# A convolution of shifted stacks: the pointwise products joined and split by type, their loads released in parts

## The chip, the cores and the metric

One Trainium2 chip; the kernel uses one core. The metric is the device time in microseconds from launch to end. TensorE (PE) multiplies, VectorE (DVE), ScalarE (ACT) and GpSimd (POOL) compute elementwise, and SyncE (SP) issues all the DMAs.

## The reference

There are two layers, of which the change touches mostly the first.

```python
# x: (8, 128, 128, 128), float32
s = concat([x shifted up, down, left, right, x], axis=1)     # 5*C channels
y = conv1x1_dw(s, w1) + conv3x3_dw(s, w2, dilation=8) + conv3x3_dw(s, w3, dilation=12)
x1 = conv1x1(y, w4) + x                                      # 5*C -> C
# second layer, on x1:
o = silu(conv3x3_dw(einsum(x1, lin1_w)))
s = o @ fc_in;  y1, y2 = mamba2(s), flip(mamba2(flip(s)))    # two scans, 64 states
o = batchnorm((y1 + y2) @ fc_out)
out = sigmoid(einsum(o, conv4_w) + conv4_b) * x1 + x1
```

Inside `mamba2` the gated result is normed: `y * rsqrt(mean(y*y) + 1e-5) * norm_w`.

## The kernel before

The program has three stages.

**Stage A** makes the five stacks, one channel after the other (128 of them). The dilated depthwise convolutions are products with banded matrices, in fp16 parts (a high and a low one of each operand), scaled by `WSCALE`. TensorE fills four PSUM banks with the four shifted stacks of half the batches (L1262), then the centre stack (L1275), the other half, and the edge columns (L1291). VectorE (L974) and ScalarE (L758) evict the shifted stacks; ScalarE evicts the centre stack (L762, three pieces) as f32 into `y4`. VectorE also prepares the next channel: `centre_taps` (L952 to L957) and `split` (L964, L966), which make the low parts. SyncE's order is written out in the loop over channels: `load_channel(c + 2)` (x planes L474, taps L479), then `store_channel(c)`: two half stores (L486), the edges (L491) and the centre stack (L494). It waits in order, so a store that isn't ready holds the loads behind it. GpSimd has nothing to do in stage A but wait for `a_end`.

**Stage B** runs over 8 batches of 32 tiles; a tile is four image rows of 128 columns (512 elements a partition). The function `run` calls each engine's `step(t, g)`: `t` is the tile of the first half (pointwise convolution and second-layer convolution), `g` that of the scan of the batch before. Batch 0 has only `t`, batches 1 to 7 have both, and a last batch has only `g`. In a step SyncE loads, stores and waits in the order of the code: the scan's input for two tiles on (`load_s4`), x1's store (L545, after `x1_done`), seven loads for the next tile but one (`load_y`, L517 to L522: stacks 0 and 1 in pieces, since their rows are shifted; stacks 2 and 3; centre; x), then y and s. All loads of a tile count on one semaphore, `y_loaded`, and both users wait for all seven. GpSimd's `correct` (L669, L672) adds edge terms and writes the end columns of stacks 2 and 3. TensorE's `pointwise` comes in two parts (part 0: centre L1313 and stack 0 L1314; part 1: stack 1 L1316, stacks 2 and 3 in pairs of 508 and 4 columns, L1318 to L1321). VectorE's `take_conv` (L1010) adds the bias and x: `x1_done`. VectorE's convolution taps are L1033, and L1038 their last sum.

In the scan half, `gated` on GpSimd (L698, L701) makes `yz`, ScalarE squares it (L839), VectorE's `norm` sums the squares (L1140) and adds an epsilon (L1142), GpSimd's `normed` raises to the power −0.5 (L706) and multiplies (L708), and TensorE transposes the result (L1455). `carried_part` (L1128) releases the second half of `inputs` (L1361) of the next step; L1096 is the next product after `norm` on VectorE.

**Stage C** multiplies, gates and stores the result. The change doesn't touch it.

Of the kernel before, what the change touches and what calls it, by code (L numbers as in the profile page):

```python
# [12 lines left out]
P = 128  # L13
# [28 lines left out]
WSCALE = 1024.0  # L42

# [64 lines left out]
def program(nc, a):  # L108
    with ExitStack() as ctx:
# [85 lines left out]
        cbias = sb("cbias", [P, 1])  # L195
        half = sb("minus_half", [P, M * 2])
# [49 lines left out]
        ed = [wk([P, B, NE]) for k in range(2)]  # L246

# [3 lines left out]
        yt = [arena[:, 18 * T + k * 7 * T:18 * T + k * 7 * T + 5 * T].rearrange("p (s t) -> p s t", t=T) for k in range(2)]  # L251
        xt = [arena[:, 18 * T + k * 7 * T + 5 * T:18 * T + k * 7 * T + 6 * T] for k in range(2)]
# [192 lines left out]
        def _(sp):  # L445
# [42 lines left out]
            def store_rest(ch):  # L488
# [3 lines left out]
                sp.wait_ge(out_act, ch.count(7))  # L492
                sp.sem_inc(passed, 1)
                sp.dma_start(s4_c[ch.c], y4[ch.slot].rearrange("p b w -> p (b w)")).then_inc(ya_stored[ch.slot], 16)  # L494
# [18 lines left out]

            def load_y(n):

                for s, to, fr in ((0, 0, W), (1, W, 0)):
                    sp.dma_start(yt[n.slot][:, s, to:to + 3 * W], st_t[n.b, :, s, n.i, fr:fr + 3 * W]).then_inc(y_loaded[n.slot], 16)  # L517
                for s, to, fr in ((0, 3 * W, 0), (1, 0, 3 * W)):
                    sp.dma_start(yt[n.slot][:, s, to:to + W], st_t[n.b, :, s, n.i, fr:fr + W]).then_inc(y_loaded[n.slot], 16)
                sp.dma_start(yt[n.slot][:, 2:4, :], st_t[n.b, :, 2:4, n.i, :]).then_inc(y_loaded[n.slot], 16)  # L520
                sp.dma_start(yt[n.slot][:, 4, :].rearrange("p (r w) -> p r w", w=W), s4_t[n.b, :, :, n.i, :]).then_inc(y_loaded[n.slot], 16)
                sp.dma_start(xt[n.slot], x_d[n.b, :, bass.ds(n.i * T, T)]).then_inc(y_loaded[n.slot], 16)  # L522
# [15 lines left out]
            def step(t, g):  # L538
                if g and not (g.known and g.c > NT - 3):
                    load_s4(g.back(-2))  # L540
                u = t and t.on(1)
                if u:
# [3 lines left out]
                if t and (not t.known or t.c < NT):  # L546
                    load_y(t.next(1))
# [85 lines left out]
        def _(pool):  # L633
# [978 lines left out]
```

## Time and profile before

| | us |
|---|---|
| median of 3 runs | 6567.02 (6566.49 to 6568.94) |
| the profiled execution | 6578.6 |
| its span | 6576.9 |
| mean granted TensorE clock | 0.936 of full speed |

| engine | busy us | share of the span |
|---|---|---|
| TensorE | 5765.0 | 88% |
| VectorE | 4580.8 | 70% |
| ScalarE | 3554.8 | 54% |
| GpSimd | 2384.6 | 36% |

The shares are means over stages with different limits, so one reads them by stretch: stage A ends near 1,404 us, batch 0 near 1,830, and each batch after it takes 532 us. A product's duration contains its fill; the distance from one start to the next is what a stream of them costs. An f32 product is recorded as two.

### The profile page before, as it was taken

To read this page: it belongs to the slowest core of one execution; us is meant where nothing else is said; L and a number is where in the kernel's file an instruction comes from. 1 tells how busy PE (TensorE), PEld (TensorE's weight loads), DVE (VectorE), ACT (ScalarE), POOL (GpSimd) and SP (SyncE) were. 2 spreads that over 40 slices of the span, in tenths; PEclk is the share of its full clock that TensorE was granted. 3 is DMA by queue.
4 is the path that set the end of the run, shared out by engine and by line. 5 is a ranking of instruction groups with operands and counts; after the bars stand their busy time and mean duration, and the time that the engine had idled before them with its cause. 6 is when DMAs were issued, how large, how long until landed. Compare 5 with 4: busy or idle time off the path is not lost.

```text
span 6576.9 us, 242737 instructions
## 1 busy us (share of the span) xinstructions
PE 5765.0 (88%) x89252; PEld 3189.0 (48%) x89252; DVE 4580.8 (70%) x8970; ACT 3554.8 (54%) x5626; POOL 2384.6 (36%) x3353
## 2 busy tenths in 40 slices
PE   8999999976679969969969988996996997998666
PEld 4444444432246646646646655664664664554222
DVE  4555555535569969969978986996996997776433
ACT  4555555533256646646656655664664664443555
POOL 0000000000046636636646655664663663554000
PEclk9999999988789989989989998998998998999888
DMA  7999999977646646646646655664664664665999
GB/s 281 334 334 335 332 336 336 333 262 167 154 140 184 181 123 183 187 120 188 184 122 183 183 160 145 186 185 125 184 184 120 183 182 144 183 181 166 388 426 411
DMA packets 851837, 1435.81 MB, mean 218 GB/s; under 512 B 106384, under 2 KB 550640, under 8 KB 792944
## 3 DMA queue, kind: packets, MB, share of 16 engines
q1 hardware_dynamic: 851440, 1430.90, 68.3%
q8 instruction: 203, 3.33, 0.2%
q14 instruction: 194, 1.59, 0.1%
HBM read 865.37 MB, written 565.19 MB: 218 GB/s over the span
## 4 chain that ended last, share of the span: by engine, by line
PE 33%; DVE 17%; issue 9%; DMA 9%; ACT 8%; DVEq 1%; SPq 1%; POOL 1%; ACTq 0%; POOLq 0%
DVE arena L1116 4%; PE bank L1370 4%; DMA result<-arena 3%; PE bank L1361 3%; DMA arena<-in_x 3%; PE bank L1316 2%; PE bank L1313 2%; PE bank L1421 2%; PE bank L1320 2%; PE bank L1314 2%; DMA arena<-y_spill 2%; PE bank L1329 2%; PE bank L1318 2%; ACT L834 2%; DVE bank L1033 2%
## 5 line engine op out<-in xcount | busy, mean ns | idle before, releaser
L1262 PE MATMUL bank<-arena 32*128 32x512 f16 x15360 | 880.1, 375 | 19.8 <-DVE arena L966 10.3
L1033 DVE SCALAR_TENSOR_TENSOR bank<-arena,dww,bank 128x512 f32<-128x512 f32 x1024 | 763.2, 745 | 35.1 <-ACT bank L798 35.1
L806 ACT ACTIVATE arena<-arena,dwb 128x512 f32<-128x512 f32 x256 | 184.9, 722 | 1101.9 <-DVE arena L1038 1101.9
L1033 DVE SCALAR_TENSOR_TENSOR arena<-arena,dww 128x512 f32<-128x512 f32 x768 | 772.3, 1006 | 0.0
L974 DVE TENSOR_SCALAR arena<-bank 128x512 f32<-128x512 f32 x512 | 329.7, 686 | 635.3 <-PE bank L1262 635.3
L706 POOL TENSOR_TENSOR rs<-ssq,minus_half 128x8 f32<-128x8 f32 x256 | 518.8, 2026 | 435.9 <-DVE ssq L1142 431.6
L698 POOL TENSOR_TENSOR arena<-arena 128x512 f32<-128x512 f32 x256 | 324.1, 1266 | 934.5 <-DVE arena L1128 934.5
L1262 PEld LDWEIGHTS bank<-arena 32*128 32x128 f16 x15360 | 371.4, 91 | 516.1 <-issue 107.8
L1116 DVE SCALAR_TENSOR_TENSOR arena<-arena,bank 128x64 f32<-128x64 f32 x2048 | 572.5, 280 | 68.4 <-PE bank L1409 3.6
L758 ACT ACTIVATE arena<-bank 128x512 f32<-128x512 f32 x512 | 276.5, 592 | 525.8 <-PE bank L1262 525.8
L658 POOL MEMSET arena<- 128x780 f32 x2 | 1.5, 747 | 1403.6 <-SPq L511 1403.6
L1275 PE MATMUL bank<-arena 32*32 32x512 f16 x15360 | 468.6, 375 | 0.0
L1361 PE MATMUL bank<-arena,wbc_h 128*64 128x512 f16 x3072 | 435.3, 394 | 18.9 <-DVE arena L1128 1.6
L1536 PE MATMUL bank<-arena,wfin 128*128 128x512 f32 x512 | 315.7, 775 | 153.6 <-DMA arena<-y_spill 145.8
L701 POOL TENSOR_TENSOR arena<-arena 128x512 f32<-128x512 f32 x256 | 392.0, 1531 | 20.1
L1370 PE MATMUL bank<-wtok_h,arena 128*128 128x128 f16 x6144 | 389.3, 220 | 0.0
L1219 DVE SCALAR_TENSOR_TENSOR arena<-arena 128x512 f32<-128x512 f32 x256 | 172.5, 690 | 297.8 <-ACT arena L893 163.9
L1313 PE MATMUL bank<-arena,w 128*128 128x512 f32 x512 | 294.5, 658 | 97.4 <-DMA arena<-in_x 96.4
L1370 PEld LDWEIGHTS bank<-wtok_h,arena 128*128 128x128 f16 x6144 | 345.5, 98 | 55.1 <-issue 55.1
L1338 PE MATMUL bank<-arena,fcdt 128*48 128x256 f32 x1024 | 180.2, 430 | 213.5 <-ACT arena L806 200.3
L834 ACT ACT_TABLE_LOAD x248 | 318.2, 1283 | 56.2 <-PE bank L1398 39.9
L819 ACT ACT_TABLE_LOAD x256 | 328.4, 1283 | 4.6
(226 smaller groups left out, 12330.7 us busy)
## 6 DMA issues: line engine op xcount, KB each, us to landing
stack_spill<-arena SPq DMA_DIRECT2D x256, 1024.0 KB, 4.0
arena<-stack_spill SPq DMA_DIRECT2D x257, 512.0 KB
arena<-s_spill SPq DMA_DIRECT2D x1024, 128.0 KB
arena<-stack_spill SPq DMA_DIRECT2D x514, 192.0 KB
arena<-y_spill SPq DMA_DIRECT2D x72, 1024.0 KB, 9.7
arena<-center_spill SPq DMA_DIRECT2D x257, 256.0 KB
arena<-in_x SPq DMA_DIRECT2D x257, 256.0 KB
arena<-in_x_planes SPq DMA_DIRECT2D x128, 512.0 KB, 6.0
```

What stands on the lines that cost most here:

```text
L701: pool.tensor_tensor(yz[:], ysum[:], zs[:], ALU.mult).then_inc(yz_done, 1)
L706: pool.tensor_tensor(rs[:], ssq[:], half[:], ALU.pow).then_inc(rs_done, 1)
L819: act.activation(Bs[:], pb[0][:], ACT.Silu, bias=cbB[:, 0:1], scale=1.0 / WSCALE).then_inc(bs_done, 1)
L834: act.activation(Lm.rearrange("p d m t -> p (d m t)"), ex_bank[:], ACT.Exp).then_inc(l_done, 1)
L974: dve.tensor_scalar(ya[ch.slot][:, hb * HB:(hb + 1) * HB, r, :], bank[r][:].rearrange("p (b w) -> p b w", w=W), 1.0 / WSCALE, None, ALU.mu ...
L1033: dve.scalar_tensor_tensor(rows(acc_odd) if j == 7 else sum_j, block_source(u, j), dww[:, j:j + 1], sum_j, ALU.mult, ALU.add).then_inc(dw_ ...
L1116: dve.scalar_tensor_tensor(dst, own[:, k, :], pd[g.slot][:, k:k + 1], pb[2 + k % 2][:, o:o + DI], ALU.mult, ALU.add).then_inc(h_done, 1)
L1262: ins = mm(bank[r][:], tw[g, j * TG:j * TG + 4 * MB], xx[g, bs, XB + COFF[j]:XB + COFF[j] + W], start=n == 0, stop=n == len(work) - 1)
L1275: ins = mm(bank[4 + hb][q * MB:(q + 1) * MB, :], tw[g, j * TG + 4 * MB:(j + 1) * TG], xx[g, hb * HB:(hb + 1) * HB, XB + COFF[j]:XB + COFF[ ...
L1313: mm(out, w4[:, 4, :], y[:, 4], start=True, stop=False)
L1361: ins = mm(pb[k][dir_rows(d), :], wbc_h[:, hw, d, k * DS:(k + 1) * DS], s4[g.slot][d][:, hs_, :], start=n == 0, stop=n == 2)
L1370: ins = mm(pb[2 + m // 2][:, o:o + P], s4[g.slot][d][:, hs_, m * P:(m + 1) * P], wtok_h[:, hw, d, :], start=False, stop=m % 2 + d == 2 and ...
```

## The change

What it does, part by part:

- The four shifted stacks are each one product of 512 columns. Stacks 2 and 3 lie in buffers one element longer (`yr`, `yl`), read with an offset of one element; the column that would come from the neighbouring row is overwritten by `correct` with the edge value, in the place where the offset read finds it.
- The stacks are stored scaled by `YSCALE`, and the weights `w4` are divided by it. The centre stack is split in stage A into two f16 parts by GpSimd (`split_center`: a copy and a subtraction of 128x1024); its store (same bytes) waits for that. In stage B its product is three f16 ones (`w4c_h`, `yc`) in place of one in f32.
- A tile's loads go out in three groups: stack 0 and the centre after `first_done` (part 0 of the tile that held the buffer), stacks 1 to 3 after `conv_done`, x after `x1_done` and behind x1's store. The consumers still wait for all seven.
- The epsilon is added on GpSimd ahead of the power; VectorE's L1142 goes.

```diff
@@ -244,12 +248,19 @@
+y4p = [wk([P, B, 2, W], F16) for k in range(2)]
...
-yt = [arena[:, 18 * T + k * 7 * T:18 * T + k * 7 * T + 5 * T].rearrange("p (s t) -> p s t", t=T) for k in range(2)]
-xt = [arena[:, 18 * T + k * 7 * T + 5 * T:18 * T + k * 7 * T + 6 * T] for k in range(2)]
+y_at = [18 * T + k * 7 * T for k in range(2)]
+yt = [arena[:, y_at[k]:y_at[k] + 2 * T].rearrange("p (s t) -> p s t", t=T) for k in range(2)]
+yr = [arena[:, y_at[k] + 2 * T:y_at[k] + 3 * T + 1] for k in range(2)]
+yl = [arena[:, y_at[k] + 3 * T + 1:y_at[k] + 4 * T + 2] for k in range(2)]
+yrl = [arena[:, y_at[k] + 2 * T:y_at[k] + 2 * T + 2 * (T + GAP)].rearrange("p (s t) -> p s t", t=T + GAP)[:, :, 0:T] for k in range(2)]
+yc = [arena[:, y_at[k] + 5 * T:y_at[k] + 6 * T].bitcast(F16).rearrange("p (r h w) -> p r h w", h=2, w=W) for k in range(2)]
+ycw = [arena[:, y_at[k] + 5 * T:y_at[k] + 6 * T].rearrange("p (r w) -> p r w", w=W) for k in range(2)]
+xt = [arena[:, y_at[k] + 6 * T:y_at[k] + 7 * T] for k in range(2)]
@@ -489,9 +502,9 @@
-        sp.wait_ge(out_act, ch.count(7))
+        sp.wait_ge(y4_split, ch.count(2))
...
-        sp.dma_start(s4_c[ch.c], y4[ch.slot].rearrange("p b w -> p (b w)")).then_inc(ya_stored[ch.slot], 16)
+        sp.dma_start(s4_c[ch.c], y4p[ch.slot].rearrange("p b h w -> p (b h w)").bitcast(F32)).then_inc(ya_stored[ch.slot], 16)
     def store_channel(ch):
@@ -511,14 +524,19 @@
+    def load_first(n):
...
+        sp.dma_start(yt[n.slot][:, 0, 0:T - W], st_t[n.b, :, 0, n.i, W:T]).then_inc(y_loaded[n.slot], 16)
+        sp.dma_start(yt[n.slot][:, 0, T - W:T], st_t[n.b, :, 0, n.i, 0:W]).then_inc(y_loaded[n.slot], 16)
+        sp.dma_start(ycw[n.slot], s4_t[n.b, :, :, n.i, :]).then_inc(y_loaded[n.slot], 16)
...
     def load_y(n):
-        for s, to, fr in ((0, 0, W), (1, W, 0)):
-            sp.dma_start(yt[n.slot][:, s, to:to + 3 * W], st_t[n.b, :, s, n.i, fr:fr + 3 * W]).then_inc(y_loaded[n.slot], 16)
-        for s, to, fr in ((0, 3 * W, 0), (1, 0, 3 * W)):
-            sp.dma_start(yt[n.slot][:, s, to:to + W], st_t[n.b, :, s, n.i, fr:fr + W]).then_inc(y_loaded[n.slot], 16)
-        sp.dma_start(yt[n.slot][:, 2:4, :], st_t[n.b, :, 2:4, n.i, :]).then_inc(y_loaded[n.slot], 16)
-        sp.dma_start(yt[n.slot][:, 4, :].rearrange("p (r w) -> p r w", w=W), s4_t[n.b, :, :, n.i, :]).then_inc(y_loaded[n.slot], 16)
+        sp.dma_start(yt[n.slot][:, 1, W:T], st_t[n.b, :, 1, n.i, 0:T - W]).then_inc(y_loaded[n.slot], 16)
+        sp.dma_start(yt[n.slot][:, 1, 0:W], st_t[n.b, :, 1, n.i, T - W:T]).then_inc(y_loaded[n.slot], 16)
+        sp.dma_start(yrl[n.slot], st_t[n.b, :, 2:4, n.i, :]).then_inc(y_loaded[n.slot], 16)
...
+    def load_x(n):
...
     def load_s4(g):
@@ -539,12 +557,22 @@
+        n = t.next(1) if t and (not t.known or t.c < NT) else None
+        if n:
+            if u:
+                sp.wait_ge(first_done, u.count())
+                sp.sem_inc(passed, 1)
+            load_first(n)
+            if u:
+                sp.wait_ge(conv_done, u.count())
+                sp.sem_inc(passed, 1)
+            load_y(n)
         if u:
             sp.wait_ge(x1_done, u.count())
...
             sp.dma_start(x1_d[u.b, :, bass.ds(u.i * T, T)], x1[u.slot][:]).then_inc(x1_stored[u.slot], 16)
-        if t and (not t.known or t.c < NT):
-            load_y(t.next(1))
+        if n:
+            load_x(n)
@@ -651,8 +681,24 @@
+    pool.memset(eps[:], DI * 1e-5).then_inc(prep, 1)
+    pool.wait_ge(prep, 18)
...
+    def split_center(ch):
...
+        pool.wait_ge(ya_stored[ch.slot], ch.back(2).dma(4))
+        pool.sem_inc(passed, 1)
+        pool.wait_ge(out_act, ch.count(7))
+        pool.sem_inc(passed, 1)
+        pool.tensor_copy(y4p[ch.slot][:, :, 0, :], y4[ch.slot]).then_inc(y4_split, 1)
+        pool.wait_ge(y4_split, ch.count(2, 1))
+        pool.sem_inc(passed, 1)
+        pool.tensor_tensor(y4p[ch.slot][:, :, 1, :], y4[ch.slot], y4p[ch.slot][:, :, 0, :], ALU.subtract).then_inc(y4_split, 1)
...
+    with pool.Fori(0, C // 2) as v:
+        for k in range(2):
+            split_center(Chan(v, k))
@@ -663,13 +709,16 @@
     def correct(n):
...
-        y = yt[n.slot].rearrange("p s (r w) -> p s r w", w=W)
...
-        for s, w0, k in ((2, 8, 0), (3, 115, 4)):
-            pool.tensor_tensor(y[:, s, :, w0:w0 + 5:4], y[:, s, :, w0:w0 + 5:4], e[:, :, :, k:k + 2].rearrange("p r n k -> p r (n k)"),
+        right = yr[n.slot][:, 0:T].rearrange("p (r w) -> p r w", w=W)
+        left = yl[n.slot][:, 1:T + 1].rearrange("p (r w) -> p r w", w=W)
+        for y, w0, k in ((right, 8, 0), (left, 115, 4)):
+            pool.tensor_tensor(y[:, :, w0:w0 + 5:4], y[:, :, w0:w0 + 5:4], e[:, :, :, k:k + 2].rearrange("p r n k -> p r (n k)"),
...
-        for s, w0, k in ((2, 0, 2), (3, W - 1, 3)):
-            pool.tensor_copy(y[:, s, :, w0:w0 + 1], e[:, :, :, k:k + 1].rearrange("p r n k -> p r (n k)")).then_inc(yfix_done, 1)
+        ends = yr[n.slot][:, 1:T + 1].rearrange("p (r w) -> p r w", w=W)[:, :, W - 1:W]
+        begins = yl[n.slot][:, 0:T].rearrange("p (r w) -> p r w", w=W)[:, :, 0:1]
+        for y, k in ((ends, 2), (begins, 3)):
+            pool.tensor_copy(y, e[:, :, :, k:k + 1].rearrange("p r n k -> p r (n k)")).then_inc(yfix_done, 1)
     def params(g):
@@ -701,10 +750,12 @@
     def normed(g):
-        pool.wait_ge(sum_done, g.count(2))
+        pool.wait_ge(sum_done, g.count())
...
-        pool.tensor_tensor(rs[:], ssq[:], half[:], ALU.pow).then_inc(rs_done, 1)
-        pool.wait_ge(rs_done, g.count())
+        pool.tensor_tensor(rs[:], ssq[:], eps[:], ALU.add).then_inc(rs_done, 1)
+        pool.wait_ge(rs_done, g.count(2, 1))
+        pool.tensor_tensor(rs[:], rs[:], half[:], ALU.pow).then_inc(rs_done, 1)
+        pool.wait_ge(rs_done, g.count(2))
@@ -835,7 +887,7 @@
     def squares(g):
...
-        act.wait_ge(sum_done, g.back(1).count(2))
+        act.wait_ge(sum_done, g.back(1).count())
...
     def take_y(g):
@@ -935,7 +987,10 @@
-    dve.wait_ge(aprep, 1)
+    dve.wait_ge(aprep, 2)
+    link(dve.tensor_scalar(w4[:], w4[:], 1.0 / YSCALE, None, ALU.mult))
+    link(dve.tensor_copy(w4c_h[:, 0], w4[:, 4, :]))
+    link(dve.tensor_tensor(w4c_h[:, 1], w4[:, 4, :], w4c_h[:, 0], ALU.subtract))
@@ -972,14 +1027,14 @@
         for r in (0, 1):
...
-                              1.0 / WSCALE, None, ALU.mult).then_inc(out_dve, 1)
+                              YSCALE / WSCALE, None, ALU.mult).then_inc(out_dve, 1)
     def evict_edges(ch):
...
-            dve.tensor_scalar(ed[ch.slot][:, :, k:k + 2], e[:, :, k:k + 2], sign / WSCALE, None, ALU.mult).then_inc(out_edge, 1)
+            dve.tensor_scalar(ed[ch.slot][:, :, k:k + 2], e[:, :, k:k + 2], sign * YSCALE / WSCALE, None, ALU.mult).then_inc(out_edge, 1)
     def finish(ch, after):
@@ -1138,8 +1193,6 @@
     def norm(g):
...
-        dve.wait_ge(sum_done, g.count(2, 1))
-        dve.tensor_scalar(ssq[:], ssq[:], DI * 1e-5, None, ALU.add).then_inc(sum_done, 1)
     def step(t, g):
@@ -1305,20 +1358,18 @@
-            y = yt[u.slot].rearrange("p s (r w) -> p s r w", w=W)
-            out = conv_bank[:].rearrange("p (r w) -> p r w", w=W)
+            y, out = yt[u.slot], conv_bank[:]
             if part == 0:
...
                 pe.wait_ge(y_loaded[u.slot], u.dma(7))
-                mm(out, w4[:, 4, :], y[:, 4], start=True, stop=False)
-                mm(out, w4[:, 0, :], y[:, 0], start=False, stop=False)
+                for n, (hw, hs_) in enumerate(((0, 0), (0, 1), (1, 0))):
+                    mm(out.rearrange("p (r w) -> p r w", w=W), w4c_h[:, hw, :], yc[u.slot][:, :, hs_, :], start=n == 0, stop=False)
+                mm(out, w4[:, 0, :], y[:, 0], start=False, stop=False).then_inc(first_done, 1)
             else:
...
                 pe.wait_ge(yfix_done, u.count(4))
-                mm(out[:, :, 0:W - 1], w4[:, 2, :], y[:, 2, :, 1:W], start=False, stop=False)
-                mm(out[:, :, W - 1:W], w4[:, 2, :], y[:, 2, :, 0:1], start=False, stop=False)
-                mm(out[:, :, 1:W], w4[:, 3, :], y[:, 3, :, 0:W - 1], start=False, stop=False)
-                mm(out[:, :, 0:1], w4[:, 3, :], y[:, 3, :, W - 1:W], start=False, stop=True).then_inc(conv_done, 1)
+                mm(out, w4[:, 2, :], yr[u.slot][:, 1:T + 1], start=False, stop=False)
+                mm(out, w4[:, 3, :], yl[u.slot][:, 0:T], start=False, stop=True).then_inc(conv_done, 1)
     def lin(t):
...

```

## Rows read from the trace of the kernel before

**Rows 1.** Windows view: stretch, busy us by engine (instructions), TensorE's granted clock, DMA share, GB/s
```profile
0.00:1400.00 1400.00, 1364.84 (x36748) 639.34 (x36752) 724.85 (x1571) 727.26 (x1151) 4.87 (x21) 1.00 0.89 327
...
1430.00:1790.00 360.00, 238.90 (x609) 102.54 (x608) 190.74 (x291) 102.53 (x204) 23.80 (x124) 0.80 0.68 164
1870.00:2320.00 450.00, 443.67 (x6110) 273.51 (x6109) 404.45 (x779) 292.62 (x474) 283.18 (x393) 1.00 0.65 182
```

**Rows 2.** Source line L1010, batch 0, then batch 1: durations, first and last start
```profile
L1010 DVE SCALAR_TENSOR_TENSOR arena<-bank,cbias,arena x32: 744/750/751, 1434.4 to 1792.8; 128x512 f32<-128x512 f32 x32
...
L1010 DVE SCALAR_TENSOR_TENSOR arena<-bank,cbias,arena x32: 743/744/752, 1870.4 to 2322.9; 128x512 f32<-128x512 f32 x32
```

**Rows 3.** Chain that ended last, 2,600 to 2,660 us: start, us, what
```profile
2611.96 0.84 PE bank L1361 x6
...
2615.48 0.86 PE bank L1314 x2
...
2618.46 0.85 PE bank L1318 x2
...
2619.43 0.96 PE bank L1320 x2
...
2622.18 0.44 PE bank L1455 x4
...
2631.62 0.70 DVE ssq L1140
...
2632.69 0.11 DVE arena L1096
...
2641.47 0.84 PE bank L1361 x6
```

**Rows 4.** GpSimd in order of time, same stretch: start, us, instruction, idle before
```profile
2616.07 0.19 POOL L684 COPY arena<-arena 128x8 f32 x1 [0.25 <-POOL arena L681]
...
2619.90 1.04 POOL L708 TENSOR_TENSOR arena<-arena,rs 128x512 f32<-128x512 f32 x1
```

**Rows 5.** Batch 0 in order of time: SyncE, GpSimd, VectorE
```profile
1456.60 0.36 SPq L545 DMA_DIRECT2D x_spill<-arena  x1
...
1470.45 0.45 POOL L669 TENSOR_TENSOR arena<-arena,edges 128x8 f32<-128x8 f32 x2 [15.50 <-DMA arena<-in_x]
...
1458.78 0.76 DVE L1033 SCALAR_TENSOR_TENSOR bank<-arena,dww,bank 128x512 f32<-128x512 f32 x1 [2.27 <-ACT bank L798]
...
1467.94 0.76 DVE L1033 SCALAR_TENSOR_TENSOR bank<-arena,dww,bank 128x512 f32<-128x512 f32 x1 [0.77 <-ACT bank L798]
```

**Rows 6.** GpSimd in order of time, during the setup
```profile
5.33 0.29 POOL L653 CAST ident_h<-ident 128x128 bf16<-128x128 f32 x1
```

**Rows 7.** The page's costliest groups: count, busy us, mean ns, idle before
```profile
L1033 DVE SCALAR_TENSOR_TENSOR bank<-arena,dww,bank 128x512 f32<-128x512 f32 x1024 | 763.2, 745 | 35.1 <-ACT bank L798 35.1
...
L1033 DVE SCALAR_TENSOR_TENSOR arena<-arena,dww 128x512 f32<-128x512 f32 x768 | 772.3, 1006 | 0.0
...
L698 POOL TENSOR_TENSOR arena<-arena 128x512 f32<-128x512 f32 x256 | 324.1, 1266 | 934.5 <-DVE arena L1128 934.5
```

**Rows 8.** Stage A in order of time: ScalarE, SyncE, VectorE
```profile
803.21 1.83 ACT L762 ACTIVATE arena<-bank 128x512 f32<-128x512 f32 x3 [0.90 <-PE bank L1275]
...
805.28 0.33 SPq L494 DMA_DIRECT2D center_spill<-arena  x1
...
807.08 0.76 SPq L479 DMA_DIRECT2D arena<-in_traw  x1
...
808.00 1.21 DVE L964 TENSOR_TENSOR arena<-arena 128x1024 f16<-128x1024 f32 x1
...
812.02 1.29 DVE L974 TENSOR_SCALAR arena<-bank 128x512 f32<-128x512 f32 x2 [1.91 <-PE bank L1262]
...
817.41 1.29 DVE L974 TENSOR_SCALAR arena<-bank 128x512 f32<-128x512 f32 x2 [3.08 <-PE bank L1262]
```

**Rows 9.** DMA view, issues: count, KB each, median us to landing
```profile
arena<-in_traw SPq DMA_DIRECT2D x128, 405.0 KB, 6.3
```

More of the change, by code:

```diff
@@ L42 @@
 WSCALE = 1024.0
+YSCALE = 0.25
+GAP = 2
 CREDIT = 128
@@ L195, in program @@
         cbias = sb("cbias", [P, 1])
+        w4c_h = sb("w4c_h", [P, 2, C], F16)
+        eps = sb("eps", [P, M * 2])
         half = sb("minus_half", [P, M * 2])
@@ L336, in program @@
         yfix_done = sem("yfix_done")
+        first_done = sem("first_two_stacks_done")
         conv_done = sem("conv_done")
+        y4_split = sem("center_split")
         x1_done = sem("x1_done")
@@ L576, in lead_in @@
             def lead_in(t):
+                load_first(t)
                 load_y(t)
+                load_x(t)
             def load_past(g):
@@ L758, in evict @@
                         act.activation(ya[ch.slot][:, bs, r, :], bank[r][:].rearrange("p (b w) -> p b w", w=W), ACT.Copy,
-                                       scale=1.0 / WSCALE).then_inc(out_act, 1)
+                                       scale=YSCALE / WSCALE).then_inc(out_act, 1)
                 act.wait_ge(rows_done, ch.count())
+                act.wait_ge(y4_split, ch.back(2).count(2))
                 for hb, to, fr in ((0, slice(0, P), slice(0, P)), (1, slice(0, DS), slice(DS, P)), (1, slice(DS, P), slice(0, DS))):
                     act.activation(y4[ch.slot][to, hb * HB:(hb + 1) * HB, :], bank[4 + hb][fr, :].rearrange("p (b w) -> p b w", w=W),
-                                   ACT.Copy, scale=1.0 / WSCALE).then_inc(out_act, 1)
+                                   ACT.Copy, scale=YSCALE / WSCALE).then_inc(out_act, 1)
             split(Chan(0, 0))
```

## The prediction

> **What bounds the kernel now.** I read the busy shares by stretch first, then the chain of work that ended last inside one steady stretch, then the instructions in order of time around each edit. Stage A (128 channels, up to 1,404 us) keeps TensorE busy 1,364.84 us of 1,400 at a granted clock of 1.00. Batch 0 of stage B (here 1,430 to 1,790) has only the tile half of a step in it: TensorE 239 of 360 us, clock 0.80, DMA share 0.68. Batches 1 to 7 (one of them is 1,870 to 2,320) run both halves: TensorE 443.67 of 450 us, VectorE 404.45 [rows 1]. Then come the last batch's scan without tiles, and stage C, which the change doesn't touch. The profiled span is 6,576.9 us and that execution took 6,578.6; the median of the runs is 6,567.02. I work savings out in the trace and take them off the median: the two differ by 0.2%, which changes none of the terms by more than 0.3 us.
>
> The pace: with both halves in it a step takes (2322.9 − 1870.4)/31 = 14.60 us; in batch 0 a tile takes (1792.8 − 1434.4)/31 = 11.56 us [rows 2]. TensorE looks like the one bound of a steady step, but the chain says that it isn't alone. It runs round a loop that closes after two steps: from the second half of TensorE's L1361 at 2611.96 through TensorE and then ScalarE to VectorE's L1140 at 2631.62, and through VectorE to the next L1361 at 2641.47 [rows 3]. That is 29.51 us for two steps, 14.75 each. In this loop a step's pointwise products are passed once in two steps, and so is VectorE's L1140 to L1096. So what is cut from either counts half.
>
> **Products of the shifted stacks.** Removed are the f32 centre product and the two pairs of 508 + 4 columns; added are two f32 products of 512 columns and three f16 ones. An f32 product of 512 columns costs 0.86 (L1314). The first pair takes from 2618.46 to 2619.43, 0.97: saves 0.11. In the second pair L1320 alone takes 0.96, since its weights come in behind a product of 4 columns; with the 4 columns' 0.12 that is 1.08 against 0.86: saves 0.22 [rows 3]. The f16 centre: the six f16 products of L1361 take 0.84 on half of the array's columns each, two at a time, so 0.28 for a round of 512 columns and 0.84 for three; a quarter of the f32 product's 0.86 is 0.215, which makes 0.64. I take 0.64, since 0.84 contains the start behind a wait: saves 0.22. Sum 0.55 us a tile, bounds 0.33 and 0.60.
>
> **The eps add moves from VectorE to GpSimd.** From L1140 at 2631.62 to L1096 at 2632.69 it is 1.07 us, of which 0.68 is the reduce; the rest is L1142, the waits on either side of it and the gap [rows 3]. Gone is at most 0.40, and at least L1142's own 0.10. I take 0.40, since the next waits can be worked off while the reduce runs. GpSimd gets one more operation of 128x8 and a wait on itself: L684, of the same size, took 0.19 behind 0.25 of such a wait. Its pow starts 0.44 later for that and 0.25 earlier for the missing L1142: 0.2 later. L708 behind the pow ended at 2619.90 + 1.04 = 2620.94, and TensorE came to L1455, which needs it, at 2622.18 [rows 3, 4]. Of these 1.2 us TensorE takes 0.55 by coming earlier and GpSimd 0.2: 0.45 is left. So nothing, but it is near.
>
> The loop after: (29.51 − 0.55 − 0.40)/2 = 14.28, 0.47 less than 14.75. Is another one next? TensorE alone is busy 443.67/450 of a step, 14.39, less 0.55: 13.84; VectorE 404.45/450 of it, 13.12, plus its gaps [rows 1]. Both stay under 14.28. Batches 1 to 7 have some 30 such steps each: 210 × 0.46 = **97 us**, bounds 210 × 0.30 = 63 and 210 × 0.60 = 126. In the last batch's 32 scan steps, which have no pointwise product, the eps add alone is in play: 0.2 × 31 = **6 us**, bounds −6 (GpSimd's 0.2 reaches TensorE) and 12.
>
> **Loads released by parts.** Before, all seven loads of a tile wait for x1_done. Batch 0 shows what that costs: x1's store goes out at 1456.60 with the loads behind it, and GpSimd's correction, which waits for the last of them, starts at 1470.45: 13.85 us [rows 5]. TensorE's products, VectorE's L1010 (behind eight taps) and SyncE make one buffer's round 2 × 11.56 = 23.1 us. After the change three loads go out at first_done, three at conv_done, and only x waits for x1_done. The first part of the products is (0.86 + 0.64) × 2 = 3.0 us at most; doubled, since a mean clock of 0.80 contains stretches at half speed [rows 1]. The round is then 3.0 + 0.4 + 13.85 = 17.3 us for two tiles, 8.6 a tile. Late next is the serial chain of the tile half: VectorE's first tap starts at 1458.78 and that of the next step at 1467.94, with no load to wait for in between: 9.16 us [rows 5]. A tile can't be faster than that. The DMA share of 0.68 over 11.56 us is 7.9 us of full work a tile, and at 9.16 it would be 0.86, which leaves little room for gaps between requests. I take 9.75 a tile, a quarter of the way back: 31 × 1.8 = **56 us**; bounds 0 (the transfers bind) and 31 × 2.4 = 74. In batches 1 to 7 TensorE is never out of work for long, so a load that lands earlier is worth nothing there. In SyncE's queue the loads now stand ahead of the stores of x1, y and s, and two new waits ahead of those; x1's store waits for VectorE anyway, which comes after conv_done, and the others get free earlier than before, as fewer loads wait for x1_done ahead of them. Cost 0; were that cover gone, 1.3 us a step (three loads at 0.4) behind each x1.
>
> **GpSimd's split of the centre in stage A.** A cast and a subtraction of 128x1024 a channel, on an engine that is idle there. The cast: L653 takes 0.29 for 128 columns and L684 0.19 for 8, so 0.10 for 120 more and 1.1 us for 1,024 [rows 4, 6]. The subtraction: L698 takes 1.27 for 512 columns of two f32 operands, so 2.3 to 2.5 us [rows 7]. With the wait on itself 3.7 us. Bounds 3.2 (the subtraction faster by its f16 operand) and 5.0 (all of it stretched as the taps of L1033 are beside GpSimd, 1006 against 745 ns) [rows 7]. Who waits? First SyncE. The centre's store was issued right behind ScalarE's L762 (803.21 + 1.83), at 805.28; it now goes at 809.0. Behind it in SyncE's order stand the x planes and the taps of a later channel (807.08, now 810.8) and the next half store [rows 8]. The taps land 6.3 us after issue in the median [rows 9], at 817.1; they are needed before the eviction that TensorE releases at 817.41 [rows 8], less 0.9 for the additions of the centre taps. That would be 0.6 late; but the queues have drained in the 3.7 us, and with 4 to 5 us to landing nothing waits. So 0, bound 0.3 a channel, 38 us. Second VectorE: L964 at 808.00 would meet the subtraction, which ends at 808.8, and be 0.8 late; VectorE sits idle 1.91 us before the eviction of 812.02 [rows 8], which takes that up. So 0. What is left is the last channel's split ahead of a_end: **4 us**, once.
>
> That VectorE has to wait for GpSimd at all is a rule, not a row of stage A: the Trainium skill, "SBUF — State Buffer", section "Who interferes with whom", says that a VectorE instruction with two inputs in SBUF is blocked for the whole of a GpSimd instruction that reads SBUF. By it L964 is late by 0.8 here; without it by nothing; the sum is the same. The trace agrees as far as it shows it: the taps that read two SBUF operands are the slower ones.
>
> **Sum.** 97 + 6 + 56 − 4 = 155; 6567 − 155 = **6412 us**.
>
> **Rivals.** (1) The transfers bind batch 0, and what is released earlier only queues earlier. For it: the share of 0.68 and 13.85 us for one tile's loads. Against it: a share under 1 has idle stretches. Batch 0 then gives nothing: 6412 + 56 = 6468. Chance 0.15. (2) A steady step is held by a chain that I counted as having slack, above all reduce, pow and L708 ahead of L1455, with 0.45 us left by my working. A step then gains 0.1: 21 + 6 + 56 − 4 = 79, 6488. Chance 0.15. (3) The other side: GpSimd's split becomes stage A's bound, by blocking VectorE's L964 and L966. The eviction of 812.02 is late once the subtraction ends after 808.00 + 1.91 = 809.9, which is a split of 4.8 us; each us above it costs 128. Against savings of 159 it decides the sign at 6.0 us, two thirds more than I count; at 7 us it costs 282: 6690. Against it: every row says 3.2 to 5.0. Chance 0.06. (4) The engines' pace is set by something that neither edit touches, and both savings go into waits: no change, 6567. Chance 0.04. (5) All gains at their ends: 74 + 126 + 12 − 4 = 208, 6359. Chance 0.05. The forecast's own case has 0.55.
>
> **How the numbers follow.** The likeliest is 6412. The range of 6350 to 6495 holds the forecast with its bounds and rivals 1, 2 and 5, and leaves out 3 and 4. What a measurement of this kernel can tell from no change is about 0.2%, 13 us: faster 0.55 + 0.15 + 0.15 + 0.05 = 0.90, same 0.04, slower 0.06.
>
> **What would show it.** In the profile after: a steady step near 14.15 us between starts of the line that adds x (14.60 now); batch 0 at 9.2 to 10 us a tile; the reduce followed by the next product after 0.7 us, not 1.07; GpSimd's cast near 1.1 and its subtraction near 2.4 us; stage A ending near 1,408. I am wrong if stage A gets longer by over 10 us (split or loads), if TensorE waits for GpSimd's L708 in steady steps, or if batch 0's DMA share goes to 0.9 without a shorter tile.

## The result and the profile after

The changed kernel takes 6501.68 us (median of 4 runs, 6495.62 to 6507.92), the kernel before in the same job 6567.98 (4 runs, 6566.49 to 6571.74). The ratio is 0.9898, 95% interval 0.9881 to 0.9915: faster by 1.0%, where 6412 us was forecast, and 7 us above the range. The profiled execution after has a span of 6,493.9 us, 83.0 less than that of before (6,576.9). The accounts below are made between these two spans. The medians differ by 66 only: the profiled execution before (6,578.6) was longer than each of the four runs, and the one after was the shortest of its four.

The stretches, in the windows view (columns as in [rows 1]), placed as there, 1,480 being where batch 0 now starts:

```profile
0.00:1400.00 1400.00, 1330.38 (x35568) 620.07 (x35572) 865.88 (x1530) 709.00 (x1117) 400.64 (x268) 1.00 0.87 317
1480.00:1780.00 300.00, 216.87 (x520) 85.72 (x518) 191.15 (x292) 102.14 (x204) 22.27 (x124) 0.86 0.87 199
1860.00:2310.00 450.00, 433.27 (x5951) 252.13 (x5942) 403.63 (x752) 294.57 (x480) 301.86 (x420) 0.99 0.69 185
```

Against [rows 1], TensorE does 35,568 matmuls in the first 1,400 us, not 36,748: stage A got slower. In batch 0 the DMA share rose from 0.68 to 0.87. The line that adds x is now L1065. Its starts, as in [rows 2], over batch 0, and over 20 steps in the middle of batch 1, before and after:

```profile
L1065 DVE SCALAR_TENSOR_TENSOR arena<-bank,cbias,arena x32: 744/750/752, 1482.9 to 1779.4; 128x512 f32<-128x512 f32 x32
```
```profile
L1010 DVE SCALAR_TENSOR_TENSOR arena<-bank,cbias,arena x21: 743/744/745, 1942.3 to 2237.2; 128x512 f32<-128x512 f32 x21
```
```profile
L1065 DVE SCALAR_TENSOR_TENSOR arena<-bank,cbias,arena x21: 744/744/746, 1926.3 to 2213.2; 128x512 f32<-128x512 f32 x21
```

The first line says that batch 0 starts 48.5 us later than before (1434.4) and that a tile takes (1779.4 − 1482.9)/31 = 9.56 us (11.56). The other two give a steady step of 14.75 before and 14.35 after. For the whole account the span is cut at three places: the first add of x, TensorE's first L1361 (now L1412), which is where the first scan step starts, and the same line in the first step of the last scan. Between the last two lie the seven batches that run both halves. After less before:

| part of the span | forecast | measured |
|---|---|---|
| stage A, to the first add of x | +4 | +48.5 |
| batch 0, to the first scan step (31 tiles: −61.9) | −56 | −62.8 |
| seven batches (3,724.1 to 3,657.0) | −97 | −67.1 |
| last scan, stage C and the rest | −6 | −1.6 |
| sum | −155 | −83.0 |

**Where stage A lost its time.** The waits view from 100 to 1,400 us (who waited, and for what; us in total, times, longest), before, then after. L1262, L758, L974 and L952 are now L1315, L809, L1029 and L1007:

```profile
DVE arena L974 <- PE bank L1262: 597.5, 242, 3.9
PEld bank L1262 <- ACT arena L758: 25.7, 60, 0.4
DVE mid_w L952 <- DMA arena<-in_traw: 12.7, 34, 0.7
```
```profile
DVE arena L1029 <- PE bank L1315: 249.5, 198, 3.8
DVE mid_w L1007 <- DMA arena<-in_traw: 228.0, 110, 3.0
PEld bank L1315 <- ACT arena L809: 79.3, 104, 2.7
ACT arena L800 <- DVE arena L1012: 56.5, 62, 2.7
PE bank L1315 <- ACT arena L809: 31.7, 19, 2.2
```

VectorE used to wait nearly only for TensorE; now it also waits 228.0 us for the centre taps (L1007), ScalarE then waits for VectorE's L1012, and TensorE for ScalarE's eviction (L809). The instructions in order of time (start, us, instruction, idle before) show one such channel:

```profile
300.35 0.17 DVE L1007 TENSOR_TENSOR mid_w<-arena 128x5 f32<-128x5 f32 x1 [2.43 <-DMA arena<-in_traw]
...
300.51 1.04 POOL L694 CAST arena<-arena 128x1024 f16<-128x1024 f32 x1 [7.31 <-ACT arena L814]
300.55 1.18 DVE L1009 TENSOR_TENSOR mid_t<-mid_mask,mid_w 128x160 f32<-128x160 f32 x1
301.73 2.13 POOL L697 TENSOR_TENSOR arena<-arena 128x1024 f16<-128x1024 f32 x1 [0.18 <-POOL arena L694]
301.76 2.28 DVE L1012 TENSOR_TENSOR arena<-arena,mid_t 128x160 f32<-128x160 f32 x1
...
304.07 0.87 ACT L800 ACTIVATE arena<-arena 128x800 f16<-128x800 f32 x1 [2.64 <-DVE arena L1012]
304.10 0.33 SPq L507 DMA_DIRECT2D center_spill<-arena  x1
304.85 1.06 ACT L809 ACTIVATE arena<-bank 128x512 f32<-128x512 f32 x2
305.12 0.35 SPq L487 DMA_DIRECT2D arena<-in_x_planes  x1
...
305.81 0.35 SPq L492 DMA_DIRECT2D arena<-in_traw  x1
...
305.97 5.11 PE L1315 MATMUL bank<-arena 32*128 32x512 f16 x60 [2.11 <-ACT arena L809]
...
313.04 3.43 PE L1315 MATMUL bank<-arena 32*128 32x512 f16 x60
```

L1009 and L1012 are 0.32 us of work each. L1009 ends 0.18 us behind the cast (L694), and L1012 as much behind the subtraction (L697). L800 and the eviction behind it are late, TensorE stands for 2.11 us, and its 60 products take 5.11 us against 3.43 for the same number at 313.04. The windows say why: the granted clock after the idle is the lower of its two levels (0.50, then 0.87 while it comes back).

```profile
304.00:306.00 2.00, 0.03 (x4) 0.04 (x8) 2.00 (x4) 1.84 (x3) 0.00 (x0) 1.00 0.61 241
306.00:308.00 2.00, 2.00 (x32) 0.91 (x36) 1.27 (x2) 0.00 (x0) 0.00 (x0) 0.78 1.09 285
308.00:310.00 2.00, 2.00 (x27) 0.70 (x22) 0.00 (x0) 0.00 (x0) 0.00 (x0) 0.50 0.91 278
310.00:312.00 2.00, 2.00 (x88) 1.16 (x88) 0.90 (x2) 0.83 (x2) 0.00 (x0) 0.87 0.98 411
```

Of the 128 channels 16 ran like this, at 13.0 to 14.8 us from one centre eviction (L814) to the next, where the others take 10.74 in the mean: together 44 of the 48.5 us. In each of these 16, and in no other, L1012 took more than 2.1 us.

**Where the steady steps gave some back.** Their own pace is as forecast; most of what is missing lies near the ends of the batches. TensorE in order of time, end of batch 1:

```profile
2275.65 1.46 PE L1412 MATMUL bank<-arena,wbc_h 128*64 128x512 f16 x10
...
2280.18 0.64 PE L1412 MATMUL bank<-arena,wbc_h 128*64 128x512 f16 x2 [3.07 <-issue]
```

L1412 stops after ten of its twelve products and stands for 3.07 us waiting for nothing that the profile shows ("issue"). After it the granted clock is 0.51 in the window from 2,280 to 2,282, and the next 24 products (L1421) take 2.52 us, not 1.51. From batch 1 on TensorE has 8 such gaps of over 0.9 us before (8.5 us in all, seven of them 1.1 us, one at each batch's end) and 17 after (25.8 us): the same seven, and ten more. The DMA view names a candidate. From 2,266 to 2,277.5 there is no packet of an instruction queue; from 2,277.5 to 2,278, while TensorE stands, there are one of 16 KB (q8) and a smaller one (q14), at a DMA share of 96.5% for data:

```profile
q1 hardware_dynamic: 115, 0.18, 96.5%
q8 instruction: 1, 0.02, 13.1%
q14 instruction: 1, 0.01, 3.9%
```

This is no single case. By the packets of the trace, each of the ten new gaps ends 1.3 to 1.6 us after a 16 KB packet of q8 has ended. In the six traces of this case in which loads go out early in all batches (this kernel, three of experiment 1, two of experiment 5) there are 68 gaps besides those at the batches' ends, and all 68 end 1.2 to 1.6 us after such a packet; in the other six traces there are 2 such gaps in all. Most of these packets, 172 to 182 from batch 1 on in any of the traces, are followed by no gap.

### The profile page after: what moved, and what is told of

Read it like the earlier page. It is cut to its first block, busy times and chain, and to the rows that moved or that the text cites. A ratio compares the mean times of both kernels' runs of the same rounds, so it can differ in the third digit from the quotient of the medians.

```text
span 6493.9 us, 243048 instructions
## 1 busy us (share of the span) xinstructions
PE 5665.5 (87%) x88484; PEld 3024.0 (47%) x88484; DVE 4701.3 (72%) x8717; ACT 3559.0 (55%) x5626; POOL 2919.7 (45%) x3866
## 4 chain that ended last, share of the span: by engine, by line
PE 37%; DVE 13%; ACT 9%; DMA 8%; issue 8%; DVEq 1%; POOL 1%; SPq 1%; ACTq 0%; POOLq 0%
PE bank L1421 4%; DMA result<-arena 4%; PE bank L1500 3%; DVE arena L1171 3%; PE bank L1412 3%; PE bank L1472 3%; PE bank L1369 2%; PE bank L1380 2%; PE bank L1367 2%; DMA arena<-in_x 2%; PE bank L1371 2%; PE bank L1372 2%; DMA arena<-y_spill 2%; PE bank L1460 2%; PE bank L1389 2%
## 5 line engine op out<-in xcount | busy, mean ns | idle before, releaser
L1315 PE MATMUL bank<-arena 32*128 32x512 f16 x15360 | 887.4, 377 | 56.7 <-ACT arena L809 36.0
L1315 PEld LDWEIGHTS bank<-arena 32*128 32x128 f16 x15360 | 373.0, 92 | 561.2 <-issue 95.7
L694 POOL CAST arena<-arena 128x1024 f16<-128x1024 f32 x128 | 138.0, 1078 | 1010.5 <-ACT arena L814 1010.5
L809 ACT ACTIVATE arena<-bank 128x512 f32<-128x512 f32 x512 | 275.3, 589 | 496.8 <-PE bank L1315 496.8
L1029 DVE TENSOR_SCALAR arena<-bank 128x512 f32<-128x512 f32 x512 | 329.7, 686 | 288.3 <-PE bank L1315 287.1
L757 POOL TENSOR_TENSOR rs<-rs,minus_half 128x8 f32<-128x8 f32 x256 | 496.8, 1940 | 20.1
L1412 PE MATMUL bank<-arena,wbc_h 128*64 128x512 f16 x3072 | 438.9, 395 | 26.2 <-issue 5.8
L1421 PE MATMUL bank<-wtok_h,arena 128*128 128x128 f16 x6144 | 392.2, 221 | 0.0
L1421 PEld LDWEIGHTS bank<-wtok_h,arena 128*128 128x128 f16 x6144 | 348.3, 99 | 55.2 <-issue 55.2
L729 POOL COPY arena<-arena 128x16 f32 (+1 forms) x256 | 137.9, 539 | 427.0 <-DVE arena L1144 427.0
```

Of the source, the lines that this page charges most:

```text
L757: pool.tensor_tensor(rs[:], rs[:], half[:], ALU.pow).then_inc(rs_done, 1)
L1029: dve.tensor_scalar(ya[ch.slot][:, hb * HB:(hb + 1) * HB, r, :], bank[r][:].rearrange("p (b w) -> p b w", w=W), YSCALE / WSCALE, None, ALU ...
L1315: ins = mm(bank[r][:], tw[g, j * TG:j * TG + 4 * MB], xx[g, bs, XB + COFF[j]:XB + COFF[j] + W], start=n == 0, stop=n == len(work) - 1)
L1412: ins = mm(pb[k][dir_rows(d), :], wbc_h[:, hw, d, k * DS:(k + 1) * DS], s4[g.slot][d][:, hs_, :], start=n == 0, stop=n == 2)
L1421: ins = mm(pb[2 + m // 2][:, o:o + P], s4[g.slot][d][:, hs_, m * P:(m + 1) * P], wtok_h[:, hw, d, :], start=False, stop=m % 2 + d == 2 and ...
```

## The experiments

Each time stands beside the kernel before on the same chip. Every step is read from the starts of the line that adds x, and the seven batches from TensorE's first L1412 of a scan, as above. The diffs are shortened.

**1. What makes stage A longer: the hold in SyncE's queue, or GpSimd beside VectorE?** Three kernels: no split at all; the split, with the centre store sent behind the next loads; and the hold alone. In the first, both parts of the centre stay zero; in the third, stores of constants stand in for the cast and the subtraction, for about as long. So the centre's share is missing from the outputs of both.

```diff
 # no split
-        sp.wait_ge(y4_split, ch.count(2))
+        sp.wait_ge(out_act, ch.count(7))
-    with pool.Fori(0, C // 2) as v: ... split_center(Chan(v, k))
 # centre later (Fori over v = 1 to C/2 - 2, ends written out)
-            load_channel(Chan(v, k + 2))
-            store_channel(Chan(v, k))            # ended with the centre
+            load_channel(Chan(v, k + 2))
+            store_center(Chan(v, k - 1))
+            store_channel(Chan(v, k))            # without the centre
 # hold only
-        pool.tensor_copy(y4p[..0..], y4[ch.slot])
+        pool.memset(y4p[ch.slot].bitcast(F32), 0.0)
-        pool.tensor_tensor(y4p[..1..], y4[ch.slot], y4p[..0..], ALU.subtract)
+        pool.memset(pz, 0.0); pool.memset(y4p[ch.slot].bitcast(F32), 0.0)
```

> The changed kernel without GpSimd's split in stage A: the two operations are gone, the centre's store waits for ScalarE alone, and what it stores is zeros (so the centre's share of the result is missing; bytes, packets and all of stage B are the same). Stage A is measured by the start of the first VectorE instruction that adds x: 1434.4 us in the kernel before, 1482.9 after. Theory (the split costs stage A its 48.5 us, by SyncE's queue and the shared port together): back to 1434 to 1438, total some 45 us under the changed kernel, about 6455. Rival (something else in the change lengthens stage A, such as the new scale or placement in memory): stays near 1480.

> The changed kernel with one edit: SyncE stores the centre stack of a channel after it has issued the next channel's loads, so that GpSimd's split holds no load; GpSimd's two operations stay as they are. Theory (the loads are late, so VectorE's centre taps L1007 to L1012 fall together with GpSimd's split): the taps are there in time, L1007 waits for no DMA, and the first x add starts near 1438; total some 40 to 45 us under the changed kernel, about 6460. Rival 1 (GpSimd against VectorE's L1019 and L1021 is enough, whatever SyncE does): stays near 1480. Rival 2 (half and half): near 1460.

> The changed kernel with GpSimd's cast and subtraction replaced by memsets of about the same length together (3.3 us; they read nothing from SBUF, and the centre stack is stored as zeros, so the centre's share of the result is missing). SyncE waits as long as before for them. Theory (late loads do harm only because VectorE's two-operand instructions then meet GpSimd's reads): L1007 still waits 2 to 3 us for the taps, but L1009 and L1012 take 0.33 us each, ScalarE is not late, and the first x add starts near 1438 to 1442. Rival (the late loads alone cost it, as the taps land too late): stays near 1480.

| kernel | median us | ratio to before | first add of x |
|---|---|---|---|
| no split | 6459.2 | 0.9821 (0.9804 to 0.9837) | 1433.2 |
| centre later | 6456.55 | 0.9826 (0.9810 to 0.9843) | 1435.7 |
| hold only | 6461.5 | 0.9836 (0.9819 to 0.9852) | 1437.1 |

Each of the three starts batch 0 some 46 to 50 us earlier than the changed kernel (1482.9), and within 3 us of the kernel before (1434.4). The lines view (VectorE, 100 to 1,400 us: count, busy us, mean ns, idle before) tells the causes apart. In the changed kernel, then with the centre later, then with the hold only:

```profile
L1019 DVE TENSOR_TENSOR arena<-arena 128x1024 f16<-128x1024 f32 x118 | 220.6, 1869 | 0.0
...
L1012 DVE TENSOR_TENSOR arena<-arena,mid_t 128x160 f32<-128x160 f32 x118 | 99.6, 844 | 4.1
```
```profile
L1030 DVE TENSOR_TENSOR arena<-arena 128x1024 f16<-128x1024 f32 x121 | 228.4, 1888 | 0.0
...
L1023 DVE TENSOR_TENSOR arena<-arena,mid_t 128x160 f32<-128x160 f32 x120 | 39.0, 325 | 4.1
...
L1018 DVE TENSOR_TENSOR mid_w<-arena 128x5 f32<-128x5 f32 x120 | 18.6, 155 | 0.0
```
```profile
L1021 DVE TENSOR_TENSOR arena<-arena 128x1024 f16<-128x1024 f32 x121 | 147.1, 1215 | 0.0
...
L1014 DVE TENSOR_TENSOR arena<-arena,mid_t 128x160 f32<-128x160 f32 x120 | 39.1, 325 | 4.1
...
L1009 DVE TENSOR_TENSOR mid_w<-arena 128x5 f32<-128x5 f32 x120 | 20.0, 167 | 218.1 <-DMA arena<-in_traw 218.1
```

With the centre later, the subtraction still blocks the VectorE work behind the taps (1,888 ns in place of 1,215), and next to nothing is lost (1.3 us): TensorE doesn't wait for that. With the hold only, the taps come as late as in the changed kernel (218.1 us of waiting against 228.0), nobody blocks the two small operations behind them (325 ns; of the 128 L1014 in this trace, 69 overlap a store of constants), and little is lost (2.7 us). So it takes both: the hold moves L1009 and L1012 into the time of the cast and the subtraction, and these block them. The Trainium skill, "SBUF — State Buffer", "Who interferes with whom", says that a VectorE instruction with two SBUF inputs is blocked by a GpSimd instruction that reads SBUF; the trace agrees with it (L1012 took 324 ns at least and 2,282 at most in the changed kernel, and 325 beside stores of constants).

**2. Was the early release worth it?** All seven loads again go out after x1_done, in all batches; the rest is as in the changed kernel.

```diff
-    load_first(n)     # behind first_done
-    load_y(n)         # behind conv_done
...
+    load_first(n)     # behind x1's store
+    load_y(n)
     load_x(n)
```

> The changed kernel with all seven loads of a tile released by x1_done and issued behind x1's store, as in the kernel before. Theory for batch 0 (the release is what shortened a tile from 11.56 to 9.57 us): back to 11.2 to 11.6 us a tile, 50 to 62 us longer. Rival (shorter products and a better clock did it): under 10.5. Steady steps: 14.33 us either way. TensorE's stalls of 2 to 3 us without a releaser near the end of each batch, which the changed kernel has and the one before has not (17 of over 0.9 us, 25.8 us in all, against 8 and 8.5 us): if the earlier loads crowd out the fetch of TensorE's instructions, they are gone here (about 8.5 us in all, batches 15 us shorter together); if they come from the changed program itself, they stay. Total by the theory: some 45 us above the changed kernel, 6547.

It took 6524.36 us (0.9932, 0.9915 to 0.9949). Batch 0 has 10.82 us a tile, between what theory and rival said: of the 2.0 us that a tile gained, the release is 1.25 (39 us). What is left, 0.74 (23 us), goes to the shorter products, the only other edit to this half of a step; no run took them apart in batch 0. I had given it all to the release. The seven batches took 3,631.3 us, 25.7 **less** than in the changed kernel, with the same steady step of 14.33 and, from batch 1 on, only the 7 gaps at the batches' ends, 7.5 us. So released early the loads gain 39 us in batch 0 and cost 26 in the batches after it.

**3. Both repairs together.** The centre later, and the early release in batch 0 alone:

```diff
+    early = t and isinstance(t.b, int)    # batch 0: its number is a constant
-    if n:
+    if n and early:
         ... load_first(n) ... load_y(n)
```

> The changed kernel with two edits: the centre's store behind the next channel's loads (as in a1_centre_later), and the loads of a tile released in parts only in batch 0; in batches 1 to 7 all seven go out after x1_done, as before. Theory: stage A as in a1 (first x add near 1435.7), batch 0 at 9.6 us a tile, and no stalls of TensorE behind its instruction fetch, so the seven batches take 3631 us together, as in p1_loads_as_before, not 3657. Profile near 6493.9 - 47 - 26 = 6421, median near 6430. Rival (the stalls have another cause and p1 lacked them by chance): seven batches near 3655, median near 6455.

It took 6440.28 us (0.9792, 0.9775 to 0.9808), 0.0106 below the changed kernel's ratio. The seven batches took 3,633.0, as with the loads as before. Batch 0 came out at 9.88 us a tile, not 9.57; in experiments 1 and 5, where its instructions are the same ones, it was between 9.50 and 9.67. So between profiled executions it moves by some 10 us, and no run says why.

**4. What each edit of a step is worth**, each undone by itself in the kernel of experiment 3: the epsilon back on VectorE; the pairs of 508 and 4 columns; the centre as one f32 product (and no split).

```diff
 # eps back
-    pool.tensor_tensor(rs[:], ssq[:], eps[:], ALU.add)
+    dve.tensor_scalar(ssq[:], ssq[:], DI * 1e-5, None, ALU.add)
 # pairs back (stack 2; stack 3 alike)
-    mm(out, w4[:, 2, :], yr[u.slot][:, 1:T + 1], start=False, stop=False)
+    mm(o[:, :, 0:W - 1], w4[:, 2, :], right[:, :, 0:W - 1], start=False, stop=False)
+    mm(o[:, :, W - 1:W], w4[:, 2, :], right[:, :, W - 1:W], start=False, stop=False)
 # centre f32
-    for n, (hw, hs_) in enumerate(((0, 0), (0, 1), (1, 0))):
-        mm(.., w4c_h[:, hw, :], yc[u.slot][:, :, hs_, :], ..)
+    mm(.., w4[:, 4, :], ycw[u.slot], ..)
```

> b1_best with the eps add on VectorE again. Prediction's working: VectorE's part of the loop gets 0.40 us back per two steps, 0.20 a step: 14.53 in place of 14.33, 210 steps, 42 us; the last scan 6 us more; median near b1 + 45. Rival (GpSimd's add, 0.5 to 0.7 us in the trace and not 0.2, takes back what VectorE gains, since TensorE's L1506 already waits for L759 by 0.1 to 0.8 us): the step stays within 0.05 of 14.33, median within 12 us of b1.

> b1_best with stacks 2 and 3 as pairs of 508 + 4 columns again (same data, same loads). Prediction's working: 0.33 us more on TensorE per tile, half of it in the two-step loop: 0.17 a step, 14.50, 35 us over the batches. Rival (TensorE has become the only bound of the step, so it counts whole): 14.66, 69 us. Batch 0 and stage A unchanged in both.

> b1_best with the centre stack in f32 from end to end: no split on GpSimd in stage A, one f32 product in place of three f16 ones in stage B. Prediction's working: 0.22 us more on TensorE per tile, half of it in the two-step loop: 0.11 a step, 23 us over the batches; stage A 2 to 4 us shorter, since the last split ahead of its end is gone; median near b1 + 20. Rival (TensorE alone bounds the step): 0.22 a step, b1 + 43. Rival 2 (the f16 products cost as much as the f32 one): b1 - 3.

The same 20 steps of batch 1: the kernel of experiment 3, then epsilon, pairs and centre undone, one fence for each:

```profile
L1080 DVE SCALAR_TENSOR_TENSOR arena<-bank,cbias,arena x21: 744/744/745, 1889.2 to 2175.8; 128x512 f32<-128x512 f32 x21
```
```profile
L1078 DVE SCALAR_TENSOR_TENSOR arena<-bank,cbias,arena x21: 744/744/745, 1892.2 to 2182.3; 128x512 f32<-128x512 f32 x21
```
```profile
L1080 DVE SCALAR_TENSOR_TENSOR arena<-bank,cbias,arena x21: 744/744/747, 1895.6 to 2184.6; 128x512 f32<-128x512 f32 x21
```
```profile
L1076 DVE SCALAR_TENSOR_TENSOR arena<-bank,cbias,arena x21: 744/744/745, 1895.8 to 2184.0; 128x512 f32<-128x512 f32 x21
```

| undone | median us | ratio to before | step us | cost a step | forecast |
|---|---|---|---|---|---|
| nothing | 6440.28 | 0.9792 | 14.33 | | |
| epsilon | 6469.92 | 0.9838 | 14.50 | 0.17 | 0.20 |
| pairs | 6474.92 | 0.9837 | 14.45 | 0.12 | 0.165 |
| centre | 6463.6 | 0.9825 | 14.41 | 0.08 | 0.11 |

By the steady step, each of the three is worth somewhat less than half of what it cuts (0.40, 0.33 and 0.22): together 0.37, where a steady step gained 0.41 from the kernel before to this one. That fits the loop of two steps of [rows 3], in which each is passed once, and not a TensorE that bounds the step alone (14.66 for the pairs, 14.55 for the centre). The whole runs say it less sharply: the seven batches are 25.3, 37.4 and 21.1 us longer, where 210 steps would make 36, 25 and 17, and the medians rise by 29.6, 34.6 and 23.3, with 45, 35 and 20 expected. So the steps outside these 20 move too, either way.

**5. Which of the early loads costs the later batches?** In the kernel of experiment 3, batches 1 to 7 release either stack 0 and the centre early, or stacks 1 to 3.

```diff
 # first early
-    if n and early:
+    if n:
         ... load_first(n)
+    if n and early:
         ... load_y(n)
 # rest early: the same, with load_first in batch 0 alone and load_y in all
```

> The best kernel so far (6440), with stack 0 (two pieces) and the centre released at first_done in all batches; stacks 1 to 3 still wait for x1_done in batches 1 to 7. Theory (what stalls TensorE's instruction fetch is the number of loads queued at the batch's end; each part carries its share): the stalls of over 0.9 us without a releaser come to some 15 us (7.5 in the best kernel, 30 to 34 where all parts are early), the seven batches to 3,645 (3,633 and 3,658), median near 6452. Rival A (only the loads that go out first, straight behind the step's first products, meet the fetch): stalls 25 us or more, seven batches 3,655, median 6462. Rival B (stacks 1 to 3 alone do it): no more than 9 us of stalls, 3,635, median 6442.

> The best kernel so far (6440), with stacks 1 to 3 released at conv_done in all batches; stack 0 and the centre wait for x1_done in batches 1 to 7. Theory (each part carries its share of the fetch's stalls): some 15 to 20 us of stalls, seven batches near 3,645, median near 6452. Rival A (only stack 0 and the centre do it): at most 9 us, 3,635, median 6442. Rival B (these alone do it): 25 us or more, 3,655, median 6462.

TensorE's gaps of over 0.9 us with no releaser come to 17.7 us with the first part early and 17.2 with the rest (7.5 with neither, 26 to 34 with both in the changed kernel and the three of experiment 1). The seven batches took 3,641.9 and 3,639.5, between the 3,633.0 with neither and the 3,657 to 3,664 with both. So each part carries a share, as the theory said, and neither rival holds. The medians were 6433.54 (0.9790, 0.9774 to 0.9806) and 6428.82 (0.9781, 0.9764 to 0.9797), below the 6452 expected of both, since batch 0 took 12 and 7 us less in their traces than in that of experiment 3. By the ratios these two and the kernel of experiment 3 can't be told apart, since the 6 to 9 us that the batches lose are less than batch 0 moves by. All three beat the changed kernel by about 1% and the kernel before by about 2%.

## Why the prediction missed

**Stage A: the step that failed is "So 0, bound 0.3 a channel".** It cost 48.5 us in place of 4, more than with the bound of 38 on top. The split's own size was right: 1.04 + 2.13 us and a wait on itself of 0.2 are 3.4, against 3.7. I followed two users of what it disturbs, one at a time: SyncE's queue (the taps would be 0.6 late) and VectorE's L964 (0.8 late, in idle time), and found each harmless. The first was mis-sized: the taps land 5.1 us after issue in the median, near the 4 to 5 that I took, but L1007 waits 2.1 us for them in the mean (228.0 us in 110 waits). Even so experiment 1 says that each is next to harmless alone. What I left out is that the late taps bring L1009 and L1012 under the cast and the subtraction, where 0.64 us of work takes 3.46. ScalarE's L800 and L809, which my working never asked about, stand behind it, and then TensorE, which also loses clock. Rival 3 had the right place and sign (GpSimd blocks VectorE, TensorE waits), yet it had the wrong instructions, L964 and L966, and set its threshold at a split of 4.8 us, where 3.4 was enough.

**Batch 0 was right in size.** 62.8 us against 56; 9.56 us a tile with 9.75 forecast, under a DMA share of 0.87, where the 7.9 us of transfers a tile that I counted would make 0.83. Rival 1 (the transfers allow nothing) fell. The share of the parts was wrong: the release alone gave 39 us of my 56 (experiment 2), and some luck is in it that the shorter products, for which I had counted nothing of their own here, gave 23 more.

**The steady step was right, the batches were not.** 14.35 with 14.28 forecast. (Over all 31 steps of batch 1 it is 14.35 as well, gaps included, where 14.15 was the sign to look for; in the kernel of experiment 3, without them, it is 14.19.) The reduce is followed by the next product after 0.7 us, as said. TensorE does wait for GpSimd's L759 now, one of the signs of being wrong: it stands in the waits view from 1,960 to 2,200 us, and the chain of a steady stretch runs past it:

```profile
PEld bank L1506 <- POOL arena L759: 13.1, 17, 0.8
```
```profile
2089.26 0.84 PE bank L1412 x6
...
2091.87 0.65 PE bank L1366 x3
...
2098.89 0.56 PE bank L1506 x4
```

L1506 takes 0.56 there, where L1455 took 0.44 [rows 3]: 0.12 in the loop of two steps, 0.06 a step, which is the size of what 14.28 lacks. The centre's three f16 products take 0.65, with 0.64 forecast. The slack that I put at 0.45 was about zero, since L755 takes 0.51 at 2,095 us, and 0.62 in the median of all, and not 0.2. Rival 2 had this place, but priced it at 0.36 a step, and the epsilon's move still gives 0.17 of its 0.20 (experiment 4). With the loads as before, the seven batches gain 3,724.1 − 3,631.3 = 92.8, against 97. The sentence that failed is "TensorE is never out of work for long, so a load that lands earlier is worth nothing there. … Cost 0". It was worth less than nothing: it cost 25.7 us, of which 18.4 are gaps near the ends of the batches, and part of the rest is clock lost behind them. Shown is that these gaps come with the early loads (experiments 2, 3 and 5), part by part. That TensorE waits in them for its own instructions is an inference. What speaks for it is that each gap that comes on top of the seven at the batches' ends stops 1.2 to 1.6 us behind a 16 KB packet of the instruction queue; no run took the fetch itself apart.

**The last scan** gained 0.7 us of the 6 (31 steps of 0.02). Its step went from 14.566 to 14.545, and with the epsilon undone (experiment 4) it is 14.570. The chain after runs through TensorE nearly all the time, from one L1412 to the next (0.70 us of VectorE in it, and no reduce):

```profile
5713.01 0.84 PE bank L1412 x6
...
5714.17 1.45 PE bank L1421 x24
5715.62 1.77 PE bank L1500 x4
...
5726.14 0.67 PE bank L1482 x32
...
5726.91 0.70 DVE arena L1183
...
5727.66 0.84 PE bank L1412 x6
```

Before, the chain of such a stretch passed VectorE's reduce:

```profile
5813.12 0.68 DVE ssq L1140
...
5814.10 0.11 DVE arena L1096
```

The add left that path, and the other loop, 0.02 us shorter, set the pace. I had asked what is next in the full steps, and not here.

**In sum,** 44.5 us of the missing 72 lie in stage A, 29.9 in the seven batches (25.7 of them from the early loads) and 4.4 in the last scan and the rest; batch 0 gave 6.8 more than forecast. The kernel of experiment 3, which repairs the two large ones, is 139 us below the kernel before in its own job (6579.37 − 6440.28).

## What to carry to other kernels

When one edit delays two things, such as a transfer in a queue and an engine that another one blocks, follow them together: ask which instructions the delay moves **into** the other's time, and who stands behind these. Release loads early where a stage waits for them: where none does, the earlier release gained nothing here and cost 25.7 us. For each stage, ask for the next loop as well as for the one you shorten.

## What the runs showed of the hardware

- A VectorE addition of 128x160 with two SBUF operands took 0.32 us alone and beside GpSimd's stores of constants, and 2.28 beside its subtraction, until that had ended.
- Here an idle TensorE cost twice: 2.11 us of standing were followed by 1.68 us more for the same 60 products, at a granted clock that went to 0.50.
- TensorE stood for up to 3.07 us in the midst of a line's products with no releaser. In six traces 68 such gaps of over 0.9 us all ended 1.2 to 1.6 us after a 16 KB packet of an instruction queue had ended; with the tile's loads released late in batches 1 to 7 there were 2 in six traces.
- GpSimd's add of 128x8 (L755) took 0.20 us at 2,283 us, with VectorE idle, and 0.51 beside VectorE's product at 2,095 us; in 8 of its 256 executions nothing ran on VectorE beside it, and all 8 took 0.20.
